# The pair table kernel: the convolutions' bias terms read from PSUM, and PSUM rings of three banks

## The diff under test

The addend of both bias operations moves from SBUF to PSUM. ScalarE writes `shift` into a PSUM bank of four tiles instead of an SBUF ring of fourteen, so the fold is cut into one of four tiles and one of three, and ScalarE waits for the fold before it writes a part again. The plain bias is copied once per layer to another bank, for the add on `state`. To free these two banks the rings `t_ps` and `p_ps` go from four banks to three; the ring `agg_t` goes from four tiles to seven.

```diff
--- before.py
+++ after.py
@@ -42,7 +42,8 @@
 NP = DGROUPS * DG * P
 PAD_NODE = N
 GROUPS = TILES // U
-PS = 4
+PS = 3
+PART = 4
 PUT = 8
 HALF = TILES // 2
 SKIP = float(1 << 20)
@@ -1129,11 +1130,12 @@
             state = self.state
             edge = sb("edge", [P, RING, P])
             res = sb("res", [P, RING, P])
-            shift = sb("shift", [P, RING, P])
-            agg_t = sb("agg_t", [P, PS, P])
+            agg_t = sb("agg_t", [P, U, P])
             out_h = sb("out_h", [P, RING, P])
             t_ps = [ctx.enter_context(nc.psum_tensor(f"c{layer}_t_ps{i}", [P, 512], F32)) for i in range(PS)]
             p_ps = [ctx.enter_context(nc.psum_tensor(f"c{layer}_p_ps{i}", [P, 512], F32)) for i in range(PS)]
+            shift_ps = ctx.enter_context(nc.psum_tensor(f"c{layer}_shift_ps", [P, PART, P], F32))
+            bias_ps = ctx.enter_context(nc.psum_tensor(f"c{layer}_bias_ps", [P, 512], F32))
 
             gathered = [sem(f"gathered{i}") for i in range(RING)]
             scattered = [sem(f"scattered{i}") for i in range(RING)] if last_layer else None
@@ -1141,9 +1143,10 @@
             res_loaded = [sem(f"res_loaded{i}") for i in range(2)]
             out_stored = [sem(f"out_stored{i}") for i in range(2)]
             joins_loaded = [sem(f"joins_loaded{i}") for i in range(2)]
-            t_done, agg_set, p_done, out_set, out_relu, local_set, local_relu, shift_set, res_set = (
+            t_done, agg_set, p_done, out_set, out_relu, local_set, local_relu, shift_set, res_set, bias_kept = (
                 sem("t_done"), sem("agg_set"), sem("p_done"), sem("out"),
-                sem("out_relu"), sem("local"), sem("local_relu"), sem("shift"), sem("res_set"))
+                sem("out_relu"), sem("local"), sem("local_relu"), sem("shift"), sem("res_set"),
+                sem("bias_kept"))
             ctx.callback(self.free, sems)
             block = ctx.enter_context(nc.Block(no_gpsimd_drain=True))
 
@@ -1153,7 +1156,7 @@
             residual = {3: self.h2_table[NP:NP + EP, :], 4: self.h3_table, 5: self.x2_slots}[layer]
             w, bias = self.gw[layer - 3], self.gb[layer - 3]
 
-            T, SCAN, W, OUT = 3, 4, 6, 8
+            T, SCAN, SHIFT, W, OUT = 3, 4, 3, 6, 8
             FOLD = OUT - 1
             DRAIN = OUT + U + 2
 
@@ -1165,6 +1168,10 @@
 
                 n = at(t, skew)
                 return n // U if n is not None and n % U == 0 else None
+
+            def part_of(n):
+
+                return 2 * (n // U) + (n % U >= PART)
 
             def half(t, g):
                 return t[:, g % 2 * U:(g % 2 + 1) * U, :].rearrange("p k c -> p (k c)")
@@ -1235,28 +1242,30 @@
                 for t in range(TILES + DRAIN):
                     n = at(t, SCAN)
                     if n is not None:
-                        s, prev = n % PS, (n - 1) % PS
+                        s, a, prev = n % PS, n % U, (n - 1) % U
 
                         end = P - 1 if (n - 1) % 2 == 0 else 0
                         v.wait_ge(t_done, n + 1)
                         if layer == 3:
                             v.wait_ge(joins_loaded[n // U % 2], 16 * (n // RING) + 16)
-                        wait_for(v, p_done, n - PS + 1)
+                        wait_for(v, p_done, n - U + 1)
                         wait_for(v, agg_set, n)
-                        nc.vector.tensor_tensor_scan(along(agg_t[:, s, :], n), along(self.joins[:, n * P:(n + 1) * P], n),
+                        nc.vector.tensor_tensor_scan(along(agg_t[:, a, :], n), along(self.joins[:, n * P:(n + 1) * P], n),
                                                      along(t_ps[s][:, 0:P], n), agg_t[:, prev, end:end + 1] if n else 0.0,
                                                      ALU.mult, ALU.add).then_inc(agg_set, 1)
-                    g = half_at(t, FOLD)
-                    if g is not None:
-
-                        v.wait_ge(res_loaded[g % 2], 16 * (g // 2) + 16)
-                        v.wait_ge(shift_set, U * g + U)
-                        nc.vector.tensor_tensor(half(res, g), half(res, g), half(shift, g), ALU.add).then_inc(res_set, 1)
+                    n = at(t, FOLD)
+                    if n is not None and n % U in (0, PART):
+
+                        r, size = n % RING, PART if n % U == 0 else U - PART
+                        v.wait_ge(res_loaded[n // U % 2], 16 * (n // RING) + 16)
+                        v.wait_ge(shift_set, n + size)
+                        nc.vector.tensor_tensor(res[:, r:r + size, :], res[:, r:r + size, :], shift_ps[:, 0:size, :],
+                                                ALU.add).then_inc(res_set, 1)
                     n = at(t, OUT)
                     if n is not None:
                         s, r = n % PS, n % RING
                         v.wait_ge(p_done, n + 1)
-                        v.wait_ge(res_set, n // U + 1)
+                        v.wait_ge(res_set, part_of(n) + 1)
                         if last_layer:
                             wait_for(v, scattered[r], 16 * (n // RING))
                         else:
@@ -1267,16 +1276,19 @@
                     if g is not None and not last_layer:
 
                         v.wait_ge(t_done, U * g + U)
+                        v.wait_ge(bias_kept, 1)
                         own = state[:, U * g:U * g + U, :]
-                        nc.vector.tensor_tensor(own, own, bias[:, None, :].broadcast_to([P, U, P]), ALU.add).then_inc(local_set, 1)
+                        nc.vector.tensor_tensor(own, own, bias_ps[:, None, 0:P].broadcast_to([P, U, P]), ALU.add).then_inc(local_set, 1)
 
             @block.scalar
             def _(act):
+                if not last_layer:
+                    nc.scalar.activation(bias_ps[:, 0:P], bias[:, :], ACT.Copy).then_inc(bias_kept, 1)
                 for t in range(TILES + DRAIN):
-                    n = at(t, 0)
-                    if n is not None:
-                        wait_for(act, res_set, n // U - 1)
-                        nc.scalar.activation(shift[:, n % RING, :], bias[:, :], ACT.Copy,
+                    n = at(t, SHIFT)
+                    if n is not None:
+                        wait_for(act, res_set, part_of(n))
+                        nc.scalar.activation(shift_ps[:, n % U % PART, :], bias[:, :], ACT.Copy,
                                              scale=self.isd_col[:, n:n + 1]).then_inc(shift_set, 1)
                     g = half_at(t, OUT + U)
                     if g is not None and not last_layer:
@@ -1305,7 +1317,7 @@
                         s = n % PS
                         pe.wait_ge(agg_set, n + 1)
                         wait_for(pe, out_set, n - PS + 1)
-                        nc.tensor.matmul(p_ps[s][:, 0:P], agg_t[:, s, :], w[:, :], start=True, stop=True).then_inc(p_done, 1)
+                        nc.tensor.matmul(p_ps[s][:, 0:P], agg_t[:, n % U, :], w[:, :], start=True, stop=True).then_inc(p_done, 1)
 
 
 def program(nc, ins, out):
```

## The computation

```python
def _graph_conv(h, edge_fea, src, dst, inv_sqrt_deg, W, b, residual, act):
    m = h[src] + edge_fea
    agg = jax.ops.segment_sum(m, dst, num_segments=h.shape[0])
    rst = agg @ W + b
    rst = rst * inv_sqrt_deg
    if residual:
        rst = rst + h
    if act:
        rst = jax.nn.relu(rst)
    return rst
...
h = _graph_conv(node_fea, edge_fea, src, dst, inv_sqrt_deg, W0, b0, True, True)
h = _graph_conv(h, edge_fea, src, dst, inv_sqrt_deg, W1, b1, True, True)
h = _graph_conv(h, edge_fea, src, dst, inv_sqrt_deg, W2, b2, False, False)
```

## The kernel as it stood

| what | value |
| --- | --- |
| median of three runs | 2616.19 us (2615.59 to 2617.78) |
| the profiled execution, its own time | 2612.5 us |
| its span in the trace | 2610.8 us |
| busy share PE, PEld, DVE, ACT, POOL | 70%, 60%, 68%, 48%, 70% |
| layer 3: first and last gather begin | 1509.1, 1775.8 us |
| layer 4: first gather begins | 1787.5 us |
| layer 5: first and last scatter begin | 2088.9, 2607.5 us |

### Profiler output for the unedited kernel

How to read it: one execution, slowest core, us unless ns; L and a number is a source line. 1 busy time by engine, 2 the same in 40 slices (tenths; PEclk the granted TensorE clock), 3 DMA queues, 4 the chain that set the end, 5 groups by cost and what they waited for, 6 DMA issues and landing times. The chain is left out here.

```text
span 2610.8 us, 42520 instructions
## 1 busy us (share of the span) xinstructions
PE 1832.8 (70%) x9807; PEld 1553.8 (60%) x9807; DVE 1780.9 (68%) x6794; ACT 1253.9 (48%) x3555; POOL 1815.3 (70%) x1778
## 2 busy tenths in 40 slices
PE   5888898288888897999999946665555544444443
PEld 5766776177777775888888845554555422323332
DVE  6999999177777775899999957665666633333332
ACT  6999999133343343777777734433434311010100
POOL 7777677777777775744444167776777677777777
PEclk9999999599999998999999966766676655555555
DMA  9999997255555554555555466664545422222221
GB/s 220 250 289 294 355 337 266 81 171 180 189 179 192 185 178 149 168 201 198 191 188 190 141 188 200 209 197 150 163 150 155 147 79 78 78 79 78 73 82 52
DMA packets 293032, 453.74 MB, mean 174 GB/s; under 512 B 49248, under 2 KB 187262, under 8 KB 292788
## 3 DMA queue, kind: packets, MB, share of 16 engines
q1 hardware_dynamic: 227778, 363.33, 43.6%
q0 software_dynamic: 59648, 85.12, 11.6%
q10 hardware_dynamic: 5362, 2.57, 0.4%
HBM read 275.70 MB, written 193.30 MB: 180 GB/s over the span
## 5 line engine op out<-in xcount | busy, mean ns | idle before, releaser
L1299 PE MATMUL c_t_ps<-ident,state 128*128 128x128 f32 x588 | 250.1, 425 | 553.1 <-DMA state<-h_table,slot_idx 433.9
L1246 DVE TENSOR_TENSOR_SCAN c_agg_t<-joins,c_agg_t,c_t_ps 128x128 f32<-128x128 uint8 x585 | 278.3, 476 | 521.1 <-PE c_t_ps L1301 516.4
L1188 POOL DMA_INDIRECT state<-h_table,slot_idx x392 | 420.3, 1072 | 139.5 <-issue 94.2
L1299 PEld LDWEIGHTS c_t_ps<-ident,state 128*128 128x128 f32 x588 | 113.4, 193 | 640.9 <-DMA state<-h_table,slot_idx 511.8
L834 PE MATMUL r_y_ps<-w,r_ht_masked 128*128 128x256 f32 x1568 | 392.5, 395 | 56.9 <-DVE r_msg L764 56.7
L1279 ACT ACTIVATE c_shift<-gb,isd_col 128x128 f32<-128x128 f32 x588 | 179.9, 387 | 444.1 <-DVE c_res L1254 435.3
L1102 PE MATMUL r_y_ps<-w,r_ht_masked 128*128 128x256 f32 x1568 | 373.0, 381 | 0.3 <-DVE r_msg L1009 0.3
L923 POOL DMA_INDIRECT r_src_p<-px_table,state_idx x196 | 200.5, 1023 | 228.6 <-PE r_t_ps L1112 189.3
L834 PEld LDWEIGHTS r_y_ps<-w,r_ht_masked 128*128 128x128 f32 x1568 | 295.4, 199 | 97.7 <-issue 63.1
L1308 PE MATMUL c_p_ps<-gw,c_agg_t 128*128 128x128 f32 x1176 | 343.0, 392 | 5.0 <-DVE c_out_h L1264 4.7
L1102 PEld LDWEIGHTS r_y_ps<-w,r_ht_masked 128*128 128x128 f32 x1568 | 284.4, 191 | 31.2 <-issue 0.4
(11 more groups left out here) (132 smaller groups left out, 4372.5 us busy)
## 6 DMA issues: line engine op xcount, KB each, us to landing
px_table<-x_ring SPq DMA_DIRECT2D x98, 512.0 KB, 10.9
c_edge<-in_edge SPq DMA_DIRECT2D x84, 448.0 KB
x_ring<-in_x SPq DMA_DIRECT2D x98, 256.0 KB
result<-res_ring SPq DMA_DIRECT2D x98, 256.0 KB
h_table<-h_ring SPq DMA_DIRECT2D x98, 256.0 KB
r_dst_bc<-dst_f SPq DMA_DIRECT2D x56, 448.0 KB, 7.3
r_pair_bc<-pairs SPq DMA_DIRECT2D x56, 448.0 KB
px_table<-r_pair SPq DMA_DIRECT2D x28, 896.0 KB, 4.7
```

What stands on the lines that cost most here:

```text
L1188: pool.indirect_dma_start(state[:, n, :], None, source[:, :], bass.IndirectOffsetOnAxis(ap=idx[:, n:n + 1], axis=0), bounds_check=EP - 1, ...
L1246: nc.vector.tensor_tensor_scan(along(agg_t[:, s, :], n), along(self.joins[:, n * P:(n + 1) * P], n), along(t_ps[s][:, 0:P], n), agg_t[:, p ...
L1299: nc.tensor.matmul(t_ps[s][:, 0:P], state[:, n, :], self.ident[:, :], start=True, stop=False, is_transpose=True)
```

## Forecast, written ahead of the run

The prediction took GpSimd's indirect DMAs to bound the convolutions. Savings of 23, 21 and 15 us, together 59 us, less 1 us for layer starts and ends, gave 2616 - 59 + 1 = 2558 us, range 2546 to 2580 us.

## On the chip

Faster: a run takes 2.5% less time than it did.

The kernel with the change took 2550.77 us (median of four runs, 2549.26 to 2551.53) against 2616.8 us before: a ratio of 0.9747, with a 95% interval of 0.973 to 0.9764. It is faster by 66 us. The profiled executions differ by 63.3 us in span (2610.8 to 2547.5 us); 62.7 us of it lie in the convolutions, which took 1099.4 us before and 1036.7 us after from the first gather to the end of the last scatter.

What follows compares the result with a forecast made beforehand.

Steps and rivals of the forecast that it cites:

- GpSimd sets the pace: In the convolutions, the length of GpSimd's indirect DMAs sets the time, not how busy VectorE or TensorE are.
- two SBUF operands are what holds GpSimd: Fold and add on state, reading two SBUF operands, hold GpSimd up; an operand in PSUM ends this, 59 us together.
- the scan and the output operation, with one operand in PSUM, don't disturb: Run once a tile beside most gathers, they seem not to disturb: the median is 4 ns above the minimum.
- gathers of layers 4 and 5: Excess of mean over median for 392 gathers, 392 x (1.072 - 1.019) = 21 us to be saved.
- The terms for layer 3: Excess of mean over median for its gathers, 196 x (1.063 - 0.944) = 23 us to be saved.
- the scatters: Excess of mean over median for 196 scatters, 196 x (1.081 - 1.005) = 15 us to be saved.
- 1 us charged for starts and ends of the layers: Cost where layers start and end, as shorter PSUM rings let TensorE run less far ahead: 1 us added.
- the second fold start: One more fold start per seven tiles on VectorE, taken as an added cost off the path.
- rings of three banks cost nothing: Shorter PSUM rings let TensorE run less far ahead, but gathers may lead by 14 tiles; only 1 us charged.

## Afterwards

### Why the prediction was right, and where it was off

Main cause of the measured outcome: GpSimd paces the convolutions, and its indirect DMAs were held when they began while VectorE ran an add with both operands in SBUF: 115 of 126 such DMAs lasted longer, until 0.81 to 0.89 us after the add's end. In the trace before that cost 63.7 us (34.2 beside folds, 29.5 beside adds on state); after the operand moved to PSUM, none of 136 DMAs that began during one of these adds was held. The time of all indirect DMAs of the convolutions fell from 840.5 to 776.5 us, by 64.0 us, and the span by 63.3 us.

- That GpSimd sets the pace held. Its instructions shortened by 64.0 us and the span followed by 63.3 us; the idle time ahead of them hardly changed (311.4 to 312.6 us). VectorE was waiting for the transposes both before (516.4 us ahead of the scans) and after (454.4 us), so its own length of work didn't matter.
- That two SBUF operands are what holds GpSimd held. With both addends put back in SBUF and nothing else, the kernel took 2583.71 us instead of 2550.77 us, and gathers of up to 1.72 us came back; with one of them back, 2569.6 and 2569.98 us, and only the add that was put back held anything. The Trainium skill says in "SBUF — State Buffer", section "Who interferes with whom", that a VectorE instruction with two SBUF inputs contends with a GpSimd instruction that reads SBUF, and one with at most one SBUF input, outside certain modes, does not. The trace agrees: 115 of the 126 DMAs that began during such an add were held, and none after the change. These DMAs take their index column from SBUF; that it is this read which is held is in line with the page, but no run took it away.
- That the scan and the output operation, with one operand in PSUM, don't disturb held: of the 658 DMAs of before that began beside no fold or state add, none was held, and some 230 of them began while one of these two ran.
- The size was low, 58 us where 66 us were measured. The term that was mis-sized is the one for gathers of layers 4 and 5. The prediction set it at 21 us, from one median of 1.019 us for both layers; but undisturbed gathers take 0.997 us in layer 4 and 1.020 us in layer 5, and the held ones sat almost all in layer 4, whose mean was 1.123 us: 196 x 0.126 = 24.7 us. It measured 25.4 us. The terms for layer 3 (23 us, measured 23.4) and for the scatters (15 us, measured 15.2) were right. The 1 us charged for starts and ends of the layers has its size in the trace: GpSimd's idle time grew by 1.2 us, and its wait where layers 4 and 5 start from 20.7 to 22.0 us. The shorter rings, for which it was charged, don't show as its cause, since with the rings alone that wait stayed at 20.7 us. The remaining 3 us or so lie between the two profiled executions, 63.3 us apart, and the medians, 66.0 us apart; the runs don't trace them to a step.
- The step that missed is the part of the split. The prediction counted the second fold start as a small cost off the path and gave the whole gain to the operands. Alone, the split takes the kernel before from 2616.55 to 2584.36 us, and 22.7 us of the 32.2 us by which the DMAs were held less come from the shorter folds (11.5 us instead of 34.2); the other 9.5 us come from DMAs that met the unchanged state adds at other moments, and why they did stays open. Going from there, the rest of the change takes away what is left, some 33 us. The shares of split and operands depend on the order in which the steps are made, since an add with an operand in PSUM holds nothing however long it is: the state add stayed whole, at 1.076 us, and none of the 45 DMAs that began during one was held. Whether an unsplit fold in PSUM would reach the same time wasn't tried; its seven tiles of float32 need more than the one bank that the change gives it.
- That rings of three banks cost nothing held: alone they gave 2616.7 us, a ratio of 1.0006 (0.9989 to 1.0023).

### What to carry to other kernels

Where GpSimd's indirect DMAs pace a stage, compare the mean of their durations with the median, for each stage apart, and look at what VectorE was running when the long ones began; an add or another operation with two SBUF inputs there is the first suspect. Putting one of the operands in PSUM removed the hold altogether here, and with one of the two operations cut into shorter ones, and no operand moved to PSUM, half of the loss went. Before such a change is credited to one of its parts, run the parts alone: here the split, which looked like a mere consequence, brought as much by itself as the step that it served.

### What the runs showed of the hardware

- The hold depended on which began first, and it was very unequal. A DMA that began 0.38 us into an add of 1.08 us took 1.51 us, while a DMA that had begun 0.24 us ahead of a fold took its 0.94 us, and the fold its 1.07 us. An add was held only when it began in the very first moments of a DMA. The fold of layer 4 below, from the kernel before, begins with a gather and lasts 1.12 us, while the gather keeps its 1.00 us:

```profile
1826.50 1.00 POOL L1188 DMA_INDIRECT state<-h_table,slot_idx  x1 [0.30 <-issue]
1826.50 1.12 DVE L1254 TENSOR_TENSOR c_res<-c_res,c_shift 128x896 f32<-128x896 f32 x1
```

  Over the traces in which folds had two SBUF operands, eleven folds began with a DMA (within 0.005 us) or up to 0.023 us behind its start; all were longer than the median of their shape by 0.03 to 0.06 us, so that each was held until 0.054 to 0.058 us after the DMA's start. Adds with two SBUF operands that began 0.055 us or more behind a DMA's start show no such hold (at most 0.03 us, which folds beside no DMA show as well), nor do the six with an operand in PSUM that began 0.019 to 0.030 us behind one. The Trainium skill ("SBUF — State Buffer", section "Summary: rules for kernel authors") has it that the second one to issue blocks until the first finishes; that fits the held DMAs, and the trace differs for the adds, which waited for the first 0.06 us of a DMA at most and then ran beside the rest of it.
- The end of a held DMA follows the end of the add by 0.81 to 0.90 us in every run that had any, where a whole undisturbed one takes 0.944 to 1.020 us. Group by group the kernel before has 0.818 against 0.944 us (gathers of layer 3), 0.871 against 0.997 (layer 4) and 0.878 against 1.005 (scatters), as medians: 0.13 us less each time. By this and by the folds above, the conflict lies in about the first 0.13 us of the DMA instruction.
- ScalarE wrote the same 128x128 tile in a median of 0.352 us to PSUM and 0.386 us to SBUF.
